# Ten destination pairs instead of nine summed by fetched rows in a graph-network kernel

## The chip, the cores and the metric

The kernel runs on one core of one Trainium2 chip. The metric is the device time of one execution in microseconds (us). Engines are named TensorE (PE in the profile, its weight loads PEld), VectorE (DVE), ScalarE (ACT), GpSimd (POOL) and SyncE (SP). A profiled execution has a span, from the first to the last instruction, and a time of its own that also holds what lies around the span.

## The reference, cut to what matters

There are 12500 nodes of 64 features and 212500 edges (100000 drawn edges in both directions and one loop per node), sorted by destination. Two layers run over them, each with a residual and a layer norm:

```
x = layernorm(x + gcn_layer(x, edges))        # two graph convolutions, elu between, softmax behind
x = layernorm(x + message_layer(x, edges))    # MLP per message, sum at the destination, MLP on [x, sum]
sum over edges:  out[dst] += h[src]           # three times in all: twice in the first layer, once in the second
```

The message MLP depends on the source alone, so the kernel runs it per node and sums its result over the edges. What costs time are three sums over the same edges, each of 64 features per node. The scaling by node degrees in the convolutions is a product with a vector before and behind a sum.

## The kernel before, in words

Nodes are laid out in 98 blocks of 128 (`NB`), and two blocks of destinations make a pair of 256 (`DP`), 49 pairs in all (`NP`). The features to be summed are kept in `HL` as two float16 halves side by side, high and low part, 128 columns per block, so that a sum in float16 products is exact enough. An edge sum is done in one of two ways.

The first `ND` = 40 pairs are summed by counts. For a pair, a matrix in 8-bit floats tells for each source and each of the 256 destinations how many edges lead from one to the other. It is a tile of 128 x 98 x 256 bytes (3136 KB), and the sum is 98 matmuls of `HL` against it, accumulated in one bank of PSUM. ScalarE copies the sum out (`sums_t`), TensorE turns it back to nodes on rows and merges the two halves with one product (`merge_parts`, called a turn in this text), and VectorE takes it into `Hf` (a take).

The last `GP` = 9 pairs are summed by fetched rows. Their edges, from tile row `TILE_0` on, are cut into `BATCHES` = 77 batches of four tiles of 128 edges. For each tile GpSimd fetches 128 rows of the row table by an indirect DMA (`Gather.fetch`, L896 to L905; the fetch itself is L903). The row table is `HL` written to DRAM by ScalarE's queue (`Parts.scalar`, L767) in seven pieces. VectorE builds the one-hot of each edge's destination in a window of 128 columns (`Gather.hots`, L911), and TensorE multiplies rows and one-hots and adds them to a PSUM bank (`Gather.sum`, L941). A bank holds 512 destinations, two pairs; a tile's window may lie in two banks, and then gives two matmuls. `SLOPE`, `SHIFT` and `LEAD` tell where a tile's window begins. The row buffers form a ring of four batches (a fetch waits until the batch four before it has been summed), the one-hots a ring of two.

Order of work:

- `prepare` (L271) finds degrees and the parts of each edge's key, and the row numbers of all fetched tiles.
- `first_sum` (L953) makes the counts as it goes. For each pair, VectorE makes one-hots (`blocks`, `lows`, `keys`, in four rounds n), TensorE makes 64 count matmuls (k = 0 to 63) with the 98 sum matmuls of the pair before threaded between them, ScalarE evicts 32 times into `region` and also expands the next pair's columns (L1128 to L1135; VectorE begins a pair when the last of these is done). SyncE stores the counts to DRAM, since the later sums need them again. Batches of fetched rows are summed at k = 7 (`EARLY`, one) and k = 40 (`LATE`, the rest), from the second pair on, 77 spread over 39 pairs. Their one-hots are built in rounds n = 1 (the pair's later ones) and n = 2 (the first one of the next pair).
- `gcn_dense`, the dense part of the first layer.
- `later_sum` (L1227), the second sum. The counts come back from DRAM, one load per pair on SyncE's queue into a ring of three buffers (`load_pair`); the pair that was last in the buffer from the sum before goes first and needs no load. The loads of the second and third pair (t = 1 and 2) are issued at the head of the stage, later ones when a buffer is free. GpSimd waits for the whole table (`wait_table`) and then fetches. Batches of rows are summed behind the matmuls h = 24 and h = 73 of each pair from t = 3 on, two a pair; three are left over and come behind the last pair. The rest of the softmax and layer norm (`Finish`) runs on VectorE and ScalarE with each take.
- `mlp`, the message MLP, its buffers laid behind the first of the three counts buffers.
- `later_sum` again, the third sum, with plain takes.
- `mlp` a second time, and the stores of the result.

Order on each engine is the order of the program; waits are semaphores written out by hand. On TensorE the turns of a pair's sums, and of gathered pairs whose bank has become full, come behind the matmuls of the next pair.

Of the kernel before, what the change touches and what calls it, by code (L numbers as in the profile page):

```python
# [25 lines left out]
F32 = mybir.dt.float32  # L26
# [9 lines left out]
P = 128  # L36
# [4 lines left out]
NB = -(-NODES // P)  # L41
# [5 lines left out]
GROUPS = NBW * WB // P  # L47
GC = 5
# [10 lines left out]
PW = 2 * WB  # L59
GP = 9  # L60
ND = NP - GP
TABLE = ND * PW
GATHER_DST = ND * DP
TILE_0 = 1353
TB = 4
BATCHES = 77
GT = BATCHES * TB
TURN = 103
GW = P
SLOPE, SHIFT, LEAD = 1928, 8, 113  # L70
BANK = 512
# [105 lines left out]
def build(nc, a, out):  # L177
    with ExitStack() as ctx:
# [87 lines left out]
        before = sb("before", [P, P], F32)  # L266
        first = sb("first", [P, GROUPS], F32)
        less = sb("less", [P, 2, GROUPS], F32)
        trash = sb("trash", [P, 1], F32)

        def prepare():  # L271
# [40 lines left out]
            with nc.psum_tensor("ps_key", [P, 2, 2, 512], F32) as ps_key, \  # L312
# [3 lines left out]
                    nc.psum_tensor("ps_tile", [P, 512], F32) as ps_tile, \  # L316
                    nc.sbuf_tensor("rows_below", [P, GROUPS], F32) as rows_below, \
                    nc.sbuf_tensor("win_deg", [P, GROUPS * WN], BF16) as win_deg, \
                    nc.sbuf_tensor("run_16", [P, GROUPS, WN], BF16) as run_16, \
# [633 lines left out]
        def first_sum(parts):  # L953
# [6 lines left out]
            ROWS = NBW // WIDE  # L960
            FIRST, EARLY, LATE = 1, LAG - 1, 40
            with nc.psum_tensor("ps_cnt", [P, RING, DUO, 256], F32) as ps_cnt, \
# [57 lines left out]
                with nc.Block() as block:  # L1020
# [14 lines left out]
                    def _(dve):  # L1035
# [37 lines left out]
                        for j in range(ND):  # L1073
                            dve.wait_ge(cols_made, j + 1)
                            for n in range(PW // BATCH):
                                blocks(j, 2 * n)
                                lows(j, n)
                                blocks(j, 2 * n + 1)
                                keys(j, 2 * n)
                                keys(j, 2 * n + 1)  # L1080
                                if n == 0 and j >= 4:
                                    for e, q in gathered_events(j - 4)[1:]:
                                        take(e, ND + q)
                                if n == 1:
                                    if j >= 3:
                                        take(event(j - 3), j - 3)
                                    for m in batches(j)[1:]:
                                        gather.hots(dve, m)
                                if n == 2:
                                    if j >= 3:  # L1090
                                        for e, q in gathered_events(j - 3)[0:1]:
                                            take(e, ND + q)
                                    if j + 1 < ND:
                                        for m in batches(j + 1)[0:1]:
                                            gather.hots(dve, m)
                        for e, q in gathered_events(ND - 4)[1:]:
# [65 lines left out]
                    def _(pe):  # L1162
# [24 lines left out]
                        for j in range(ND):  # L1187
                            for k in range(PW):
# [14 lines left out]
                                if k == LAG - GAP and j >= 3:  # L1203
                                    turn(event(j - 3))
                                if k == EARLY:
                                    for m in batches(j)[0:1]:
                                        gather.sum(pe, m, free)
                                if k == LATE:
                                    for m in batches(j)[1:]:
                                        gather.sum(pe, m, free)  # L1210
# [16 lines left out]
        def later_sum(tag, nth, finish):  # L1227


            FIRST, PLACES = 3, (24, 73)  # L1230
            with nc.psum_tensor("ps_sum" + tag, [P, 2, 512], F32) as ps_sum, \
# [12 lines left out]
                def batches(t):  # L1244

                    done = [min(len(PLACES) * max(0, k - FIRST), BATCHES) for k in (t, t + 1)]
                    return range(done[0], done[1] if t < ND - 1 else BATCHES)

# [22 lines left out]
                with nc.Block() as block:  # L1271
                    @block.sync
                    def _(sp):
                        for t in range(1, ND):
                            if t >= 3:
                                sp.wait_ge(summed, t - 2)
                            load_pair(sp, order[t], t % 3, loaded)

# [6 lines left out]
                    def _(pe):  # L1285
# [10 lines left out]
                        for t in range(ND):  # L1296
                            if t:
                                pe.wait_ge(loaded[t % 3], 16 * (t // 3 + (t % 3 > 0)))
                            if t >= 2:
                                pe.wait_ge(copied, events(t - 2)[0][0] + 1)  # L1300
                            for h in range(NB):
                                if t == 0 and h % parts.CUT == 0:
                                    pe.wait_ge(parts.low_made, h // parts.CUT + 1)
                                mm = nc.tensor.matmul(ps_sum[:, t % 2, 0:DP], HL[:, h, :], counts8[t % 3][:, h, :],  # L1304
                                                      start=h == 0, stop=h == NB - 1)
                                if h == NB - 1:
                                    mm.then_inc(summed, 1)
                                if h in PLACES:
                                    k = PLACES.index(h)
                                    for m in batches(t)[k:k + 1]:  # L1310
                                        gather.sum(pe, m, free)
                            if t:
                                for e, _ in events(t - 1):
                                    turn(e)
                        for m in batches(ND - 1)[len(PLACES):]:
                            gather.sum(pe, m, free)
                        for e, _ in events(ND - 1):
# [25 lines left out]
                    def _(dve):  # L1343
# [12 lines left out]
                        parts.vector(dve)  # L1356
                        for m in batches(0):
                            gather.hots(dve, m)
                        for t in range(ND):
                            if t + 1 < ND:  # L1360
                                for m in batches(t + 1)[0:len(PLACES)]:
                                    gather.hots(dve, m)
                            if t:
                                for e, _ in events(t - 1):
                                    take(e)
                        for m in batches(ND - 1)[len(PLACES):]:
                            gather.hots(dve, m)
                        for e, _ in events(ND - 1):
# [255 lines left out]
        def mlp(tag, width, w1, w2, w3, hb, b3, last):  # L1624


            with nc.psum_tensor("ps_t" + tag, [P, 2, 512], F32) as ps_t, \
# [4 lines left out]
                bufs = [share((P, slots, width), (P, cols), (P, UN), (P, UN), (P, UB, F), (P, 4, UB),  # L1632
                              start=NB * DP + c * MLP_BYTES) for c in range(2)]
                into, into_t, hid_1, hid_2, res, sums = zip(*bufs)
# [264 lines left out]
```

## Time and profile before

| | us |
|---|---|
| median of 3 runs | 2167.35 (2162.83 to 2170.91) |
| profiled execution, its own time | 2169.61 |
| its span | 2167.7 |
| TensorE busy | 1917.6 (88%) |
| VectorE busy | 1201.5 (55%) |
| ScalarE busy | 923.8 (43%) |
| GpSimd busy | 1204.5 (56%) |
| prepare and what leads to the first sum, from the span's start | to 131.65 |
| first sum | to 872 |
| dense part of the first layer | to 979 |
| second sum | to 1497 |
| message MLP | to 1579 |
| third sum | to 2068 |
| last MLP and stores | to 2167.7 |

Busy times are unions of an engine's instructions. Matmuls are pipelined: one is recorded with some 270 ns though the next starts 110 ns later, so the spacing of starts is what one costs. An indirect DMA on GpSimd is recorded with the time that GpSimd spends on issuing it, not with its landing. "idle before <-releaser" names what ended the wait.

### The profile page before, as it was taken

The numbers are of one execution on the slowest core, as the hardware profiler recorded it, in microseconds if no ns is written. First come the engines' busy times: TensorE is split into PE (matmuls) and PEld (weight loads), VectorE is DVE, ScalarE is ACT, GpSimd is POOL, SyncE is SP. The second block draws the span as 40 slices with busy tenths as digits, with TensorE's granted clock in tenths as the row PEclk, the third lists the DMA queues.
The fourth block names the chain that finished last, engine by engine and source line by source line (L and its number), as shares of the span: only waits on it lengthen the run. The fifth ranks groups of instructions, "written<-read, shape, count | busy, mean of one in ns | idle before, by whom it ended". The sixth has DMA issues, their size and how long they took to land. (4 is left out here: it accounts for less than half of the span.)

```text
span 2167.7 us, 42804 instructions
## 1 busy us (share of the span) xinstructions
PE 1917.6 (88%) x17527; PEld 1685.9 (78%) x17527; DVE 1201.5 (55%) x2258; ACT 923.8 (43%) x1916; POOL 1204.5 (56%) x1007
## 2 busy tenths in 40 slices
PE   0149999999999999997999999995979999999997
PEld 0138888888888888686898989893668999999964
DVE  6789999999999996562334343435520010101058
ACT  6559999999999997551000000001310000000043
POOL 3257887788778661201766666661007666666610
PEclk9999999999999999988999999997999999999998
DMA  4334545444545544008677777750086777777502
GB/s 124 89 131 188 197 192 195 193 192 193 199 192 195 196 192 183 1 0 360 248 297 283 292 283 293 296 215 3 0 344 236 305 300 294 306 297 289 198 14 46
DMA packets 70772, 436.26 MB, mean 201 GB/s; under 512 B 32195, under 2 KB 36280, under 8 KB 55480
## 3 DMA queue, kind: packets, MB, share of 16 engines
q1 hardware_dynamic: 35992, 387.08, 45.4%
q0 software_dynamic: 31568, 36.89, 6.5%
q10 hardware_dynamic: 3024, 9.64, 1.1%
q8 instruction: 136, 2.23, 0.4%
q14 instruction: 52, 0.43, 0.1%
HBM read 292.25 MB, written 141.28 MB: 200 GB/s over the span
## 5 line engine op out<-in xcount | busy, mean ns | idle before, releaser
L903 POOL DMA_INDIRECT rows<-table_dram,row_idx x924 | 1136.3, 1230 | 601.8 <-issue 236.0
L1304 PE MATMUL ps_sum<-region,HL 128*128 128x256 fp8e4 x7840 | 903.2, 274 | 5.0 <-DVE HL L789 5.0
L1304 PEld LDWEIGHTS ps_sum<-region,HL 128*128 128x128 f16 x7840 | 766.4, 99 | 94.9 <-DVE HL L789 5.2
L1156 ACT ACTIVATE region<-ps_cnt 128x392 uint16<-128x392 f32 x1280 | 615.6, 515 | 67.3 <-PE ps_cnt L1194 55.4
L1173 PE MATMUL ps_out<-region,HL 128*128 128x256 fp8e4 x3920 | 641.5, 273 | 1.4 <-ACT sums_t L1110 1.4
L1194 PE MATMUL ps_cnt<-hot_k,hot_l 128*128 128x196 bf16 x2560 | 574.1, 250 | 51.8 <-DVE hot_k L1056 51.1
L1173 PEld LDWEIGHTS ps_out<-region,HL 128*128 128x128 f16 x3920 | 364.3, 98 | 30.3 <-issue 1.9
L1331 ACT ACTIVATE sums_t<-ps_sum 128x256 f32<-128x256 f32 x80 | 30.7, 383 | 790.9 <-PE ps_sum L1304 746.6
L911 DVE TENSOR_TENSOR hot_g<-rel,iota_k 128x512 f16<-128x512 f16 x231 | 97.2, 423 | 448.2 <-PE ps_g L941 447.0
L1194 PEld LDWEIGHTS ps_cnt<-hot_k,hot_l 128*128 128x128 bf16 x2560 | 252.9, 99 | 81.7 <-ACT region L1156 50.7
L1056 DVE TENSOR_TENSOR hot_k<-hot_b,weight 128x1600 bf16<-128x1600 bf16 x320 | 301.5, 982 | 0.0
L1044 DVE TENSOR_TENSOR hot_b<-block,iota_k 128x800 bf16<-128x800 f16 x320 | 181.6, 568 | 58.9 <-ACT weight L1135 58.9
L1067 DVE TENSOR_TENSOR hot_l<-soft,iota_k 128x2048 bf16<-128x2048 f16 x160 | 194.6, 1216 | 0.0
L941 PE MATMUL ps_g<-hot_g,rows 128*128 128x128 f16 (+7 forms) x1116 | 95.0, 212 | 10.8 <-DVE hot_g L911 10.8
L949 PE MATMUL ps_node<-merge,sums_t 128*128 128x64 f32 x588 | 84.6, 270 | 8.5 <-ACT sums_t L1331 7.4
L817 DVE COPY Hf<-ps_node 128x128 f32<-128x128 f32 x49 | 14.3, 292 | 136.3 <-PE ps_node L949 136.3
L941 PEld LDWEIGHTS ps_g<-hot_g,rows 128*128 128x128 f16 x1116 | 76.3, 98 | 16.6 <-issue 12.2
L949 PEld LDWEIGHTS ps_node<-merge,sums_t 128*128 128x128 f32 x588 | 78.3, 196 | 11.0 <-ACT sums_t L1331 8.0
L840 DVE TENSOR_TENSOR soft<-Hf,ps_node 128x128 f32<-128x128 f32 x49 | 14.1, 287 | 128.2 <-PE ps_node L949 127.8
L830 ACT ACTIVATE soft<-soft 128x128 f32<-128x128 f32 x49 | 15.2, 309 | 133.8 <-DVE soft L846 133.8
L1529 POOL TENSOR_TENSOR region<-Hf,dinv 128x448 f32 (+1 forms) x14 | 13.7, 983 | 99.5 <-PE ps_t L1576 52.8
L1595 PEld LDWEIGHTS ps_f<-w_fuse,region 128*128 128x128 f32 x392 | 51.5, 212 | 5.1 <-issue 1.9
(191 smaller groups left out, 1288.8 us busy)
## 6 DMA issues: line engine op xcount, KB each, us to landing
region<-counts_dram SPq DMA_DIRECT2D x78, 3136.0 KB, 10.7
counts_dram<-region SPq DMA_DIRECT2D x40, 3136.0 KB, 10.7
rows<-table_dram,row_idx POOLq DMA_INDIRECT x924
table_dram<-HL ACTq DMA_DIRECT2D x21, 448.0 KB, 15.2
out_dram<-X SPq DMA_DIRECT2D x13, 224.0 KB
region<-row_first_in SPq DMA_DIRECT2D x1, 832.0 KB, 4.4
region<-edge_rows_in,row_of POOLq DMA_INDIRECT x25, 3.7
region<-edge_rows_in SPq DMA_DIRECT2D x1, 309.0 KB
```

Of the source, the lines that this page charges most:

```text
L903: nc.gpsimd.indirect_dma_start(out=rows[:, TB * k + i, :], out_offset=None, in_=self.table, in_offset=bass.IndirectOffsetOnAxis(ap=row_idx ...
L911: nc.vector.tensor_tensor(hot_g[:, n % self.HOTS, :, :].rearrange("p t (s q) -> p t s q", q=WIDE), rel_4[:, TB * n:TB * n + TB, :].unsquee ...
L941: mm = nc.tensor.matmul(self.bank(b)[:, lo - BANK * b:up - BANK * b], rows[:, TB * k + i, :], hot_g[:, n % self.HOTS, i, lo - at:up - at], ...
L949: mm = nc.tensor.matmul(to[:, F * c:F * c + F], sums_t[:, P * c:P * c + P], merge[:, :], start=True, stop=True)
L1044: nc.vector.tensor_tensor(hot_b[:, at, :, :].rearrange("p w (s q) -> p w s q", q=WIDE), block_4[:, b, PART * part:PART * part + PART, :].u ...
L1056: nc.vector.tensor_tensor(hot_k[:, part_slot(j, part), :, :, :].rearrange("p w d (s q) -> p w d s q", q=WIDE), hot_b[:, part % (BATCH // P ...
L1067: nc.vector.tensor_tensor(hot_l[:, n % 2, :, :].rearrange("p w (s q) -> p w s q", q=WIDE), lo_4[:, b, own, :].unsqueeze(2).broadcast_to((P ...
L1156: nc.scalar.activation(duo_out(buffer(j), d), duo_in(d), ACT.Copy).then_inc(evicted, 1)
L1173: mm = nc.tensor.matmul(ps_out[:, 0:DP], HL[:, h, :], counts8[buffer(j)][:, h, :], start=h == 0, stop=h == NB - 1, skip_group_check=True)
L1194: mm = nc.tensor.matmul(ps_cnt[:, d % RING, k % DUO, 0:KEYS], hot_l[:, k // BATCH % 2, k % BATCH, :], hot_k[:, part_slot(j, k // PART), k ...
L1304: mm = nc.tensor.matmul(ps_sum[:, t % 2, 0:DP], HL[:, h, :], counts8[t % 3][:, h, :], start=h == 0, stop=h == NB - 1)
L1595: mm = nc.tensor.matmul(ps_f[:, F * k:F * k + F], neg[c][:, m, place(k):place(k) + P], w_fuse[:, m, :], start=m == 0, stop=m == 1)
```

## The change

One pair moves from counts to fetched rows (40 and 9 become 39 and 10), with the tile constants that belong to it: 86 batches. The batches of the first sum are put at k = 7, 28 and 46, at most one at each place; those of the later sums at h = 16, 49 and 82, from t = 2 on, spread evenly so that none is left behind the last pair. One-hots are built to match: in the first sum the next pair's first batch in round n = 3, in the later sums a pair's third batch at the head of its own round. In the later sums SyncE waits for the row table before it issues the load of t = 2. As 39 pairs leave another buffer filled at the end than 40 do, the later sums number their buffers by `slot(t)`, and the MLP's buffers begin at the first counts buffer. Two small tensors (`first`, `less`) are given to `prepare` alone.

```diff
-GP = 9
+GP = 10
 ND = NP - GP
-TABLE = ND * PW
+TABLE = -(-ND * PW // (GC * P)) * GC * P
-TILE_0 = 1353
+TILE_0 = 1317
 TB = 4
-BATCHES = 77
+BATCHES = 86
 GT = BATCHES * TB
-TURN = 103
+TURN = 115
-SLOPE, SHIFT, LEAD = 1928, 8, 113
+SLOPE, SHIFT, LEAD = 1928, 8, 128
...
 def first_sum(parts):
-            FIRST, EARLY, LATE = 1, LAG - 1, 40
+            FIRST, PLACES = 1, (LAG - 1, 28, 46)
...
                                 if n == 1:
                                     if j >= 3:
                                         take(event(j - 3), j - 3)
-                                    for m in batches(j)[1:]:
+                                    for m in batches(j)[1:2]:
                                         gather.hots(dve, m)
                                 if n == 2:
+                                    for m in batches(j)[2:3]:
+                                        gather.hots(dve, m)
                                     if j >= 3:
                                         for e, q in gathered_events(j - 3)[0:1]:
                                             take(e, ND + q)
-                                    if j + 1 < ND:
-                                        for m in batches(j + 1)[0:1]:
-                                            gather.hots(dve, m)
+                                if n == 3 and j + 1 < ND:
+                                    for m in batches(j + 1)[0:1]:
+                                        gather.hots(dve, m)
...
-                                if k == EARLY:
-                                    for m in batches(j)[0:1]:
-                                        gather.sum(pe, m, free)
-                                if k == LATE:
-                                    for m in batches(j)[1:]:
+                                if k in PLACES:
+                                    for m in batches(j)[PLACES.index(k):PLACES.index(k) + 1]:
                                         gather.sum(pe, m, free)
...
 def later_sum(tag, nth, finish):
-            FIRST, PLACES = 3, (24, 73)
+            FIRST, PLACES = 2, (16, 49, 82)
...
                 def batches(t):
 
-                    done = [min(len(PLACES) * max(0, k - FIRST), BATCHES) for k in (t, t + 1)]
-                    return range(done[0], done[1] if t < ND - 1 else BATCHES)
+                    done = [BATCHES * max(0, k - FIRST) // (ND - FIRST) for k in (t, t + 1)]
+                    return range(*done)
+
+                def slot(t):
+
+                    return (t + (nth - 1) * (ND - 1)) % 3
...
                         for t in range(1, ND):
+                            if t == 2:
+                                parts.wait_table(sp)
                             if t >= 3:
                                 sp.wait_ge(summed, t - 2)
-                            load_pair(sp, order[t], t % 3, loaded)
+                            load_pair(sp, order[t], slot(t), loaded)
...
-                        for m in batches(ND - 1)[len(PLACES):]:
-                            gather.sum(pe, m, free)
                         for e, _ in events(ND - 1):
                             turn(e)
...
                         parts.vector(dve)
-                        for m in batches(0):
-                            gather.hots(dve, m)
                         for t in range(ND):
+                            for m in batches(t)[2:]:
+                                gather.hots(dve, m)
                             if t + 1 < ND:
-                                for m in batches(t + 1)[0:len(PLACES)]:
+                                for m in batches(t + 1)[0:2]:
                                     gather.hots(dve, m)
                             if t:
                                 for e, _ in events(t - 1):
                                     take(e)
-                        for m in batches(ND - 1)[len(PLACES):]:
-                            gather.hots(dve, m)
...
 def mlp(tag, width, w1, w2, w3, hb, b3, last):
-                              start=NB * DP + c * MLP_BYTES) for c in range(2)]
+                              start=c * MLP_BYTES) for c in range(2)]
```

## Rows read from the trace of the kernel before

**Rows 1.** First sum by windows: stretch, its length, busy us (instructions), clock, DMA.
```profile
core 0: us, PE busy (x) PEld busy (x) DVE busy (x) ACT busy (x) POOL busy (x), PEclk, DMA share, GB/s
131.65:872.00 740.35, 697.57 (x7053) 636.86 (x7053) 664.12 (x926) 658.60 (x1485) 547.47 (x309) 1.00 0.48 189
```

**Rows 2.** Timeline of VectorE, two pairs begin in the first sum: start, us, instruction.
```profile
436.36 0.58 DVE L1044 TENSOR_TENSOR hot_b<-block,iota_k 128x800 bf16<-128x800 f16 x1 [1.33 <-ACT weight L1135]
...
454.29 0.57 DVE L1044 TENSOR_TENSOR hot_b<-block,iota_k 128x800 bf16<-128x800 f16 x1 [1.33 <-ACT weight L1135]
```

**Rows 3.** Timeline of ScalarE where the pair of 454.29 begins.
```profile
453.86 0.40 ACT L1135 ACTIVATE weight<-signT 128x256 bf16<-128x256 bf16 x1
...
458.20 1.43 ACT L1156 ACTIVATE region<-ps_cnt 128x392 uint16<-128x392 f32 x3 [1.15 <-PE ps_cnt L1194]
```

**Rows 4.** Timeline of GpSimd in two pairs of the first sum.
```profile
454.09 0.95 POOL L903 DMA_INDIRECT rows<-table_dram,row_idx  x1 [0.30 <-issue]
...
463.32 8.39 POOL L903 DMA_INDIRECT rows<-table_dram,row_idx  x1 [0.30 <-issue]
...
563.79 1.13 POOL L903 DMA_INDIRECT rows<-table_dram,row_idx  x1 [0.30 <-issue]
...
580.36 0.95 POOL L903 DMA_INDIRECT rows<-table_dram,row_idx  x1 [0.30 <-issue]
```

**Rows 5.** Line L903 within 125 to 880: ns min/median/max, starts; waits in us, times.
```profile
L903 POOL DMA_INDIRECT rows<-table_dram,row_idx x308: 940/1311/11556, 131.6 to 823.9; - x154
...
  PE ps_g L941: 59.9, 23
```

**Rows 6.** Timeline of TensorE, one pair of the second sum.
```profile
1053.48 2.89 PE L1304 MATMUL ps_sum<-region,HL 128*128 128x256 fp8e4 x25
...
1056.43 5.51 PE L1304 MATMUL ps_sum<-region,HL 128*128 128x256 fp8e4 x49
...
1065.02 2.89 PE L1304 MATMUL ps_sum<-region,HL 128*128 128x256 fp8e4 x25
```

**Rows 7.** Timeline of TensorE where the later sums begin.
```profile
1018.39 2.89 PE L1304 MATMUL ps_sum<-region,HL 128*128 128x256 fp8e4 x25
1030.95 0.61 PE L937 MATMUL ps_g<-HL,zero_w 128*128 128x512 f16 x1 [9.66 <-DMA rows<-table_dram,row_idx]
...
1041.94 2.89 PE L1304 MATMUL ps_sum<-region,HL 128*128 128x256 fp8e4 x25
...
1630.10 0.61 PE L937 MATMUL ps_g<-HL,zero_w 128*128 128x512 f16 x1 [8.63 <-DMA rows<-table_dram,row_idx]
```

**Rows 8.** Windows of 4 us at the second sum's begin.
```profile
1016.00:1020.00 4.00, 4.00 (x39) 3.64 (x38) 1.27 (x5) 0.39 (x1) 0.00 (x0) 1.00 1.09 402
...
1028.00:1032.00 4.00, 1.05 (x7) 0.72 (x8) 0.00 (x0) 0.00 (x0) 2.89 (x4) 0.50 0.18 48
```

**Rows 9.** Timeline of GpSimd, first and 33rd fetch of the second sum.
```profile
1022.02 1.04 POOL L903 DMA_INDIRECT rows<-table_dram,row_idx  x1 [83.47 <-DMA table_dram<-HL]
...
1062.21 0.94 POOL L903 DMA_INDIRECT rows<-table_dram,row_idx  x1 [0.30 <-PE ps_g L941]
```

**Rows 10.** Timeline of ScalarE: the table's first piece in the first two sums.
```profile
122.04 0.35 ACTq L767 DMA_DIRECT2D table_dram<-HL  x1
...
983.88 0.34 ACTq L767 DMA_DIRECT2D table_dram<-HL  x1
```

**Rows 11.** DMA issues, from the page: KB each, median us to landing.
```profile
region<-counts_dram SPq DMA_DIRECT2D x78, 3136.0 KB, 10.7
```

**Rows 12.** Timeline of VectorE, the second sum's tail: two takes begin, the last operation.
```profile
1471.42 0.29 DVE L840 TENSOR_TENSOR soft<-Hf,ps_node 128x128 f32<-128x128 f32 x1 [7.69 <-PE ps_node L949]
...
1475.37 0.29 DVE L840 TENSOR_TENSOR soft<-Hf,ps_node 128x128 f32<-128x128 f32 x1
...
1496.61 0.29 DVE L862 TENSOR_REDUCE stat<-soft 128x2 f32<-128x128 f32 x1
```

**Rows 13.** Timeline of TensorE, the third sum's tail.
```profile
2061.96 1.66 PE L949 MATMUL ps_node<-merge,sums_t 128*128 128x64 f32 x12
```

**Rows 14.** Timeline of VectorE, the third sum's last take.
```profile
2067.44 0.29 DVE L817 COPY Hf<-ps_node 128x128 f32<-128x128 f32 x1 [0.57 <-PE ps_node L949]
```

More of the change, by code:

```diff
@@ L266, in build @@
         before = sb("before", [P, P], F32)
-        first = sb("first", [P, GROUPS], F32)
-        less = sb("less", [P, 2, GROUPS], F32)
         trash = sb("trash", [P, 1], F32)
@@ L317, in prepare @@
                     nc.sbuf_tensor("rows_below", [P, GROUPS], F32) as rows_below, \
+                    nc.sbuf_tensor("first", [P, GROUPS], F32) as first, \
+                    nc.sbuf_tensor("less", [P, 2, GROUPS], F32) as less, \
                     nc.sbuf_tensor("win_deg", [P, GROUPS * WN], BF16) as win_deg, \
@@ L1297, in _ @@
                             if t:
-                                pe.wait_ge(loaded[t % 3], 16 * (t // 3 + (t % 3 > 0)))
+                                pe.wait_ge(loaded[slot(t)], 16 * (t // 3 + (t % 3 > 0)))
                             if t >= 2:
@@ L1303, in _ @@
                                     pe.wait_ge(parts.low_made, h // parts.CUT + 1)
-                                mm = nc.tensor.matmul(ps_sum[:, t % 2, 0:DP], HL[:, h, :], counts8[t % 3][:, h, :],
+                                mm = nc.tensor.matmul(ps_sum[:, t % 2, 0:DP], HL[:, h, :], counts8[slot(t)][:, h, :],
                                                       start=h == 0, stop=h == NB - 1)
```

## The prediction

> **What bounds the kernel now.** I read the busy time by stretches first, then the timeline of each engine inside one pair of the first sum, then TensorE at the start, in the middle and at the end of the later sums, and last who held the row fetches. The three sums fill most of the span; what stands between them is not touched.
>
> In the first sum no engine is full: of 740 us TensorE is busy 698, VectorE 664, ScalarE 659 [rows 1]. A pair takes 17.93 us, the distance of the two VectorE rows [rows 2], and each begins behind a wait of 1.33 us for ScalarE's weight expansion. That expansion ends at 454.26, VectorE starts at 454.29, and ScalarE itself, done with the old pair, stands 1.15 us until the new pair's first counts come at 458.20 [rows 3]. So the pair is a loop: ScalarE's first 26 evictions, its last expansion, VectorE's first one-hots, TensorE, ScalarE again. VectorE has 1.33 us of slack per pair and TensorE about 1 us.
>
> The row fetches run beside it on GpSimd, unevenly. Undisturbed ones come every 1.25 us (32 of them from 1022.02 to 1062.21 in a later sum [rows 9]). In the first sum I see two cycles. In one, twelve start from 563.79 to 580.36, all inside one pair. In the other, seven start from 454.09 to 463.32, and the seventh stays 8.39 us, until VectorE stands still at its pair's end [rows 4]; then it repeats. The 308 fetches start from 131.6 to 823.9, with 59.9 us of waiting for free row buffers among them [rows 5]. Without that wait this is (823.9 + 1.5 - 131.6 - 59.9) / 308 = 2.06 us each.
>
> In the later sums TensorE sets the pace. A pair with two batches takes 1065.02 - 1053.48 = 11.54 us; 49 matmuls take 5.51, so 0.109 each, 25 of them 2.73, and what is left of 1056.43 - 1053.48 is 0.22 for a batch [rows 6]. A pair without batches is then 11.1. Each later sum also has one hole: at the first batch TensorE waits 9.66 (second sum) and 8.63 us (third) for fetched rows [rows 7]. From 1018.39 to 1041.94 one pair takes 23.55, which is 12.0 over the normal one; 2.35 of this is more than the wait, and the granted clock stands at 0.50 (1.2 GHz) in that stretch [rows 8]. The third sum then loses about 8.63 + 2.35 = 11.0. The rows are late because the row table is: its first piece is issued at 983.88, fetching starts at 1022.02, 38 us on [rows 9, 10]; the DMA engines are full meanwhile (share 1.09, 402 GB/s [rows 8]). In the first sum, with no counts load beside it, the same took 131.6 - 122.04 = 9.6 us [rows 5, 10].
>
> **The change part by part.** The sum is made against the profiled execution's own 2169.6 us (span 2167.7 and 1.9 around it), which is 2.3 above the median shown.
>
> *One pair less in the first sum*: 40 become 39, -17.9 [rows 2]. Its counts write goes too, off the path. At the end one more gathered pair has to be merged, added and turned: +1, from three turns in 1.66 us with a copy and an add between [rows 13].
>
> *More batches in the first sum*: 86 over 38 pairs, 2.26 a pair instead of 1.97. TensorE pays 0.22 each, under its 1 us of slack. VectorE's hot builds of the next pair's first batch move behind the last one-hots, into the 1.33 us wait; a third build fits as well. Cost nothing; without that cover it would be 9 x 0.22 = 2 us.
>
> *Whether rows come in time in the first sum* is the open cost. 344 fetches at 2.06 us need 708 us. The last batch's place is 46 of 64 steps into the last pair, which starts near 131.6 + 38 x 18 = 816 (17.93, and a little more where a full bank is merged) and so comes to it at about 829; from 131.6 that leaves 697. Shortage 11 us. From below it is nothing: at twelve a pair there are 456 places for 344 fetches. From above: at seven a pair only 266 of 344 come, and 78 have to be issued while everything stands, at 1.25 [rows 9], 98 us. I take 11, since the mean of rows 5 holds both cycles of rows 4 as they mixed here. A third batch shortens VectorE's pause every fourth pair, which should break the seven-cycle rather than feed it.
>
> The Trainium skill speaks against this part: "SBUF — State Buffer", section "SBUF: two separate sides", says that VectorE in a two-port mode and GpSimd share a port pair as an exclusive lock, and that a DMA issued from GpSimd starves while VectorE holds it. The trace goes further than one instruction: the 8.39 us of rows 4 span some ten of VectorE's. By that rule every fetch is exposed, and the result is the first rival below.
>
> *One pair less in each later sum*: -11.1; nine batches more: 9 x 0.22 = +2.0 each [rows 6].
>
> *The third counts load behind the table.* 38 us at 402 GB/s are 15.3 MB, nearly five tables of 3.2 MB: four counts loads of 3136 KB [rows 11] went beside it. Now it is one. Alone the table took 9.6 us; with a whole load beside it 6.4 MB at 402 GB/s take 16 [rows 8, 10]. So fetching starts between 993.5 and 1000, not at 1022, and the first batch's rows are there some 9 us later (1030.95 - 1022.02 [rows 7, 9]), ahead of its place in t = 2, at 1009. The hole goes: -12.0 and -11.0. What is late next is the held load: from its issue 10.7 us to landing [rows 11], so 1004 to 1011, and TensorE would begin t = 2 at 1018.39 - 11.1 = 1007.3. Wait 0 to 3.4; I take 1 in each sum, and 12 (the old hole, clock included) as far end. Queued behind it on SyncE is only t = 3's load, which then follows at once and has 11.5 us.
>
> *Spread batches.* GpSimd needs 86 x 4 x 1.256 = 432 us [rows 9]. TensorE took from 1041.94 to 1471.42 for 36 pairs, 11.93 a pair with its stops at full banks [rows 7, 12]; 37 such pairs and 12 more batches take 444. So supply keeps up by 12 us and by its earlier start; I cost it at nothing (if fetches were 5% slower, up to 10 us a sum).
>
> *The tail of the second sum.* From 1471.42 to 1496.90 VectorE does five takes of 3.95 us, with three trailing batches between them, and the last centring [rows 12]. Afterwards no batch trails and four takes are left (two counted, two gathered pairs): 4 x 3.95 + 2.4 (8 of a take's 13 operations) = 18.2 instead of 25.5, -7.3. *Of the third*: from 2061.96 to 2067.73, 5.8 [rows 13, 14]; four short turns with nothing between take about 3, so -2.8.
>
> The moved tensors and dense-stage buffers cost nothing: the same bytes elsewhere. The wider row-number table adds under 0.3 us.
>
> Sum: first sum -17.9 + 1 + 11 = -5.9; second -11.1 + 2.0 - 12.0 + 1 - 7.3 = -27.4; third -11.1 + 2.0 - 11.0 + 1 - 2.8 = -21.9. Together -55.2: 2114.4 on the profiled scale, 2112 on the median's.
>
> **The rivals.** (1) *VectorE starves the fetches.* The first sum stays in the seven-cycle, TensorE stands for rows about 98 us: 2112 + 87 = 2199, slower. For it: eighteen of the 40 pairs hold a fetch of over 8 us like that of rows 4, and need rises from 7.9 to 9.05 a pair. Against it: once TensorE stands VectorE stands too, the fetch gets through and the cycle breaks; the twelve-cycle more than pays back. It decides from 66 us of standing (17.9 - 1 + 27.4 + 21.9). Between it and the forecast, 30 to 66 us of standing give 2131 to 2167.
> (2) *The counts wait takes the place of the row wait.* If t = 2's load lands some 10 us late, each later sum keeps nearly the old hole: 2112 + 2 x 11 = 2134. For it: 10.7 is a median beside row fetches. Against: the engines have nothing else then.
> (3) *Rows are never short*: 2112 - 11 = 2101. For it: the ring hides four batches, and in the first sum before TensorE never waits for rows, though the seven-cycle of rows 4 lasts up to seven pairs.
>
> **How the numbers follow.** Forecast 0.60 (own range 2100 to 2128, which is standing of 0 to 25 us and waits at t = 2 of 0 to 3.4), rival 3 0.15, rival 2 0.10, the stretch between 0.08, rival 1 0.07. Range 2098 to 2140. A measurement of this kernel can tell about 0.5%, 11 us: faster than 2156.5 are the forecast, rivals 2 and 3 and most of the stretch, 0.90; same 0.04; slower 0.06.
>
> **What would show it.** Right: 39 pairs at 17.93 us; TensorE without a hole over 4 us in the later sums; fetching some 14 us behind the table's first piece; no row build after the last counted pair. Wrong: TensorE waiting for fetched rows in the first sum (sum of these waits over 25 us), a wait for counts at t = 2 over 4 us with the clock at 0.50 behind it, or row waits late in the later sums.

## The result: 18 us faster, a third of what was forecast

The changed kernel takes 2149.67 us in the median of four runs (2143.60 to 2151.88), the kernel before 2167.69 beside it: a ratio of 0.9916, 95% interval 0.9902 to 0.9930. Forecast were 2112 us and a range of 2098 to 2140; the time is above it. The profiled execution took 2151.88 us with a span of 2150.1.

| stretch (us) | before | after | change | forecast |
|---|---|---|---|---|
| first sum, from its first one-hots to the dense part | 741.3 | 749.4 | +8.1 | -5.9 |
| dense part of the first layer | 112.0 | 115.0 | +3.0 | 0 |
| second sum to the MLP's first matmul | 516.7 | 501.6 | -15.1 | -27.4 |
| message MLP | 83.0 | 82.6 | -0.4 | 0 |
| third sum to the last MLP's first matmul | 485.2 | 472.7 | -12.5 | -21.9 |
| last MLP and stores | 98.9 | 97.6 | -1.3 | 0 |

The dense part's 3 us are no part of the change: in eleven of the twelve other profiles below that run this code it takes 111 to 112 us, in one 115.

**The first sum.** First its window, then the fetch line (as [rows 1] and [rows 5]):

```profile
core 0: us, PE busy (x) PEld busy (x) DVE busy (x) ACT busy (x) POOL busy (x), PEclk, DMA share, GB/s
131.09:880.54 749.45, 692.13 (x6927) 629.53 (x6927) 653.68 (x917) 642.73 (x1449) 586.54 (x345) 0.99 0.48 184
```

```profile
L903 POOL DMA_INDIRECT rows<-table_dram,row_idx x344: 940/1272/11552, 132.2 to 837.5; - x172
...
  PE ps_g L941: 16.8, 5
...
  PEld ps_g L941: 16.3, 7
  PE ps_g L941: 14.6, 5
```

GpSimd now waits only 16.8 us for free row buffers (59.9 before), and the last two lines are new: TensorE waits for rows, where before there was no such wait. The two lines must not be added: at five places the matmul (PE, 14.6 us) and its weight load (PEld) wait for the same rows, and the two other waits of the weight loads are 0.16 us each. So TensorE stands in five places, 1.4, 2.7, 5.5, 2.1 and 2.9 us long, 14.6 us in all. One of them in the timelines of GpSimd, TensorE and VectorE:

```profile
561.91 8.71 POOL L903 DMA_INDIRECT rows<-table_dram,row_idx  x1 [0.30 <-issue]
...
580.34 0.94 POOL L903 DMA_INDIRECT rows<-table_dram,row_idx  x1 [0.30 <-issue]
...
586.58 0.95 POOL L903 DMA_INDIRECT rows<-table_dram,row_idx  x1 [0.30 <-issue]
```

```profile
582.36 0.61 PE L941 MATMUL ps_g<-hot_g,rows 128*128 128x98 f16 x8 [5.46 <-DMA rows<-table_dram,row_idx]
```

```profile
586.66 1.23 DVE L1067 TENSOR_TENSOR hot_l<-soft,iota_k 128x2048 bf16<-128x2048 f16 x1 [6.43 <-PE ps_cnt L1196]
```

Three pairs with seven fetches each went before (the fetch of 561.91 is the third of over 8 us in a row). Then the ring has no batch left that is ready, TensorE stands, VectorE stands behind it, and while VectorE stands the fetches come every 1.25 us, eighteen in this pair, which takes 25.8 us instead of 17.9.

That is 7.8 us more for 5.5 us of waiting. The windows of 4 us behind the stands of 5.5, 2.1 and 2.9 us have a granted clock of 0.57 to 0.63, so mostly the 1.2 GHz level; behind the other two stands it stays at 1.00:

```profile
584.00:588.00 4.00, 4.00 (x28) 3.26 (x27) 1.34 (x2) 2.40 (x7) 3.00 (x4) 0.63 0.13 25
720.00:724.00 4.00, 4.00 (x28) 3.10 (x28) 2.00 (x3) 1.72 (x4) 3.39 (x3) 0.57 0.09 16
744.00:748.00 4.00, 4.00 (x27) 3.20 (x25) 2.73 (x4) 2.28 (x6) 3.20 (x3) 0.58 0.11 21
748.00:752.00 4.00, 4.00 (x43) 3.73 (x41) 1.53 (x3) 4.00 (x11) 3.09 (x4) 1.00 0.16 25
```

In the first three TensorE is busy throughout, with 27 or 28 matmuls; in the fourth, at 1.00, it has 43.

**The start of the later sums.** ScalarE issues the table's first piece at 995.55; the first fetch and TensorE (answering to [rows 7 and 9]):

```profile
1011.42 0.98 POOL L903 DMA_INDIRECT rows<-table_dram,row_idx  x1 [63.50 <-DMA table_dram<-HL]
...
1020.20 0.94 POOL L903 DMA_INDIRECT rows<-table_dram,row_idx  x1 [0.30 <-issue]
```

```profile
1021.87 2.03 PE L1309 MATMUL ps_sum<-region,HL 128*128 128x256 fp8e4 x17 [2.20 <-DMA region<-counts_dram]
...
1024.04 0.39 PE L941 MATMUL ps_g<-hot_g,rows 128*128 128x128 f16 x4
...
1030.98 0.61 PE L941 MATMUL ps_g<-hot_g,rows 128*128 128x128 f16 x4 [2.95 <-DMA rows<-table_dram,row_idx]
...
1038.35 1.91 PE L1309 MATMUL ps_sum<-region,HL 128*128 128x256 fp8e4 x16
...
1606.94 3.26 PE L1309 MATMUL ps_sum<-region,HL 128*128 128x256 fp8e4 x17 [3.35 <-DMA region<-counts_dram]
...
1617.28 0.40 PE L941 MATMUL ps_g<-hot_g,rows 128*128 128x128 f16 x4 [2.61 <-DMA rows<-table_dram,row_idx]
...
1624.81 2.02 PE L1309 MATMUL ps_sum<-region,HL 128*128 128x256 fp8e4 x17
```

Fetching starts 15.9 us behind the table's first piece (38 before; forecast some 14). But the hole is not gone. TensorE is ready for t = 2 at 1021.87 - 2.20 = 1019.67 and begins t = 3 at 1038.35: 18.68 us, 7.1 more than a pair of 11.54. In the third sum it is 1624.81 - 1603.59 = 21.22, 9.7 more. The waits make 5.2 and 6.0 of it. The rest goes with the clock: 0.84 and 0.74 granted over two windows of the second sum and 0.63 over one of the third, so in part at the 1.2 GHz level (17 matmuls take 3.26 us at 1606.94 and 2.03 us at 1021.87):

```profile
1028.00:1032.00 4.00, 1.05 (x8) 0.86 (x8) 0.37 (x1) 0.00 (x0) 3.09 (x4) 0.84 1.01 413
1032.00:1036.00 4.00, 4.00 (x30) 3.18 (x28) 0.05 (x1) 0.00 (x0) 3.08 (x4) 0.74 1.00 409
...
1608.00:1612.00 4.00, 4.00 (x26) 2.98 (x25) 0.42 (x1) 0.00 (x0) 3.09 (x4) 0.63 1.00 412
```

**Full banks and tails.** When a bank is full, TensorE turns three sums in a row and waits for ScalarE:

```profile
1154.47 1.00 PE L949 MATMUL ps_node<-merge,sums_t 128*128 128x64 f32 x8
1157.32 0.66 PE L949 MATMUL ps_node<-merge,sums_t 128*128 128x64 f32 x4 [1.84 <-ACT sums_t L1334]
...
1474.63 1.29 PE L949 MATMUL ps_node<-merge,sums_t 128*128 128x64 f32 x8
```

Such pairs take 14.5 to 16.4 us in the second sum (15.9 in the mean) and 12.6 to 12.9 in the third, some 4.4 and 1.1 over their neighbours of 11.5 to 11.8. Ten pairs fill four banks before the tail, nine fill three: one more stop in each sum, which the forecast did not have. The tails came as forecast: from TensorE's turns at 1474.63 to the MLP's first matmul 22.6 us instead of 29.8 (-7.3, forecast -7.3), in the third sum 3.8 instead of 6.8 (-3.0, forecast -2.8).

### The profile page after: what moved, and what is told of

Read it like the earlier page. It is cut to its first block and busy times, and to the rows that moved or that the text cites. A ratio compares the mean times of both kernels' runs of the same rounds, so it can differ in the third digit from the quotient of the medians.

```text
span 2150.1 us, 42386 instructions
## 1 busy us (share of the span) xinstructions
PE 1895.8 (88%) x17277; PEld 1663.3 (77%) x17277; DVE 1196.0 (56%) x2265; ACT 907.5 (42%) x1880; POOL 1315.1 (61%) x1115
## 5 line engine op out<-in xcount | busy, mean ns | idle before, releaser
L903 POOL DMA_INDIRECT rows<-table_dram,row_idx x1032 | 1246.6, 1208 | 468.6 <-issue 304.6
L1309 PE MATMUL ps_sum<-region,HL 128*128 128x256 fp8e4 x7644 | 888.0, 275 | 10.6 <-DMA region<-counts_dram 5.5
L1309 PEld LDWEIGHTS ps_sum<-region,HL 128*128 128x128 f16 x7644 | 747.3, 99 | 98.2 <-DMA region<-counts_dram 5.8
L1158 ACT ACTIVATE region<-ps_cnt 128x392 uint16<-128x392 f32 x1248 | 600.1, 514 | 89.9 <-PE ps_cnt L1196 78.5
L1175 PE MATMUL ps_out<-region,HL 128*128 128x256 fp8e4 x3822 | 631.8, 274 | 1.6 <-ACT sums_t L1112 1.6
L1196 PE MATMUL ps_cnt<-hot_k,hot_l 128*128 128x196 bf16 x2496 | 564.6, 252 | 49.7 <-DVE hot_k L1056 49.7
L911 DVE TENSOR_TENSOR hot_g<-rel,iota_k 128x512 f16<-128x512 f16 x258 | 108.9, 424 | 329.3 <-PE ps_g L941 327.9
L941 PE MATMUL ps_g<-hot_g,rows 128*128 128x128 f16 (+9 forms) x1224 | 105.7, 213 | 20.2 <-DMA rows<-table_dram,row_idx 20.2
L941 PEld LDWEIGHTS ps_g<-hot_g,rows 128*128 128x128 f16 x1224 | 84.8, 98 | 29.4 <-DMA rows<-table_dram,row_idx 22.4
L1680 POOL COPY X<-region 128x448 f32 (+1 forms) x14 | 8.1, 582 | 85.6 <-DVE region L1755 85.6
```

What stands on the lines that cost most here:

```text
L903: nc.gpsimd.indirect_dma_start(out=rows[:, TB * k + i, :], out_offset=None, in_=self.table, in_offset=bass.IndirectOffsetOnAxis(ap=row_idx ...
L911: nc.vector.tensor_tensor(hot_g[:, n % self.HOTS, :, :].rearrange("p t (s q) -> p t s q", q=WIDE), rel_4[:, TB * n:TB * n + TB, :].unsquee ...
L941: mm = nc.tensor.matmul(self.bank(b)[:, lo - BANK * b:up - BANK * b], rows[:, TB * k + i, :], hot_g[:, n % self.HOTS, i, lo - at:up - at], ...
L1158: nc.scalar.activation(duo_out(buffer(j), d), duo_in(d), ACT.Copy).then_inc(evicted, 1)
L1175: mm = nc.tensor.matmul(ps_out[:, 0:DP], HL[:, h, :], counts8[buffer(j)][:, h, :], start=h == 0, stop=h == NB - 1, skip_group_check=True)
L1196: mm = nc.tensor.matmul(ps_cnt[:, d % RING, k % DUO, 0:KEYS], hot_l[:, k // BATCH % 2, k % BATCH, :], hot_k[:, part_slot(j, k // PART), k ...
```

## The experiments

Each was timed in three rounds beside the kernel before, whose medians there were 2164 to 2167. "Standing" is TensorE waiting for rows. Lengths of single stretches are read from one profiled execution of each run.

**1. Three fetches of four in the first sum.**

```diff
-                    for i in range(TB):
+                    for i in range(TB - (self.nth == 0 and n >= self.RING)):
```

(and the count of landings that TensorE waits for, lowered to match)

> Changed kernel, but in the first sum only three of each batch's four row fetches are issued from the fifth batch on (262 fetches instead of 344); TensorE and VectorE do the same work on old rows, so the sums of the gathered pairs are not the reference's. Theory 'rows are short': even at seven fetches a pair 39 pairs bring 266, so TensorE's waits for rows go and the first sum (749 us from its first pair to the dense part) falls by 22 to 27 us; total about 2125. Rival 'the work grew' (the third batch, its one-hots, the merges of five banks cost the time, not the rows): the first sum stays within 5 us of 749, total 2145 to 2150.

2124.06 us (ratio 0.9811, 0.9788 to 0.9833). The first sum is 726.84 us, 22.6 less, and in its fetch line nobody waits for rows; GpSimd waits for the ring instead:

```profile
L904 POOL DMA_INDIRECT rows<-table_dram,row_idx x262: 940/1314/11550, 131.1 to 811.1; - x131
...
  PE ps_g L942: 124.3, 54
```

So the missing rows cost 22.6 us, though TensorE's waits for them are only 14.6. Pair by pair, the five pairs with such a wait are 21.0 us longer than the same pairs here: 14.6 is the waiting, 0.4 is the rest of the two pairs behind whose waits the clock stays at 1.00, and 6.0 is the rest of the three behind whose waits it falls. Without all this the first sum is 14.5 below the one before; forecast for the pair and the end's turn were 16.9.

**2. A ring of six batches.**

```diff
-            RING, HOTS = 4, 2
+            RING, HOTS = 6, 2
```

> Changed kernel with a ring of six row batches instead of four; room for it comes from five weights that are loaded in the dense part instead of at the start. Theory 'the ring is too short to bridge a run of the seven-fetch cycle' (in the mean the fetches would be fast enough): the pairs of over 20 us go, standing for rows falls from some 25 to under 10 us, total 2130 to 2137. Rival 'the fetches are too few in all' (344 of them at 2.03 us plus their waits fill the stage): a longer ring changes the standing by under 5 us, total 2145 to 2150. The later sums change by under 2 us each by either.

2133.65 us (0.9863, 0.9834 to 0.9892): first sum 734.88, 6.5 us of standing, two long pairs (21.0 and 20.9 us) left. Of the 22.6 us, 14.6 were then a matter of bridging, not of too few fetches in all; in another profile with the same first sum (experiment 8) it is 738.89, so 11 to 15. The third sum gains 4.0 us as well, more than was expected.

**3. The later sums' first batch one pair later.**

```diff
-            FIRST, PLACES = 2, (16, 49, 82)
+            FIRST, PLACES = 3, (16, 49, 82)
```

> Changed kernel with the later sums' first batch in pair t = 3 instead of 2 (FIRST = 3; 86 batches over 36 pairs, all else as it is). Theory 'the first rows are late behind two counts loads': the row wait of 3 us and the slow-clock stretch behind it go, the counts wait at t = 2 (2.2 and 3.3 us) stays; 4 to 6 us less in each later sum, total about 2140. Rival 'the DMA engines are full to about 40 us into the sum, whatever waits': the wait moves to the counts of t = 3 or to the rows there, each later sum within 2 us, total 2147 to 2151. Second rival 'supply at 2.39 batches a pair falls behind': row waits at the end, slower.

2141.34 us (0.9887, 0.9862 to 0.9912), 8.3 less than the changed kernel. TensorE in the second sum:

```profile
1019.26 10.87 PE L1309 MATMUL ps_sum<-region,HL 128*128 128x256 fp8e4 x98 [2.54 <-DMA region<-counts_dram]
...
1032.43 0.39 PE L941 MATMUL ps_g<-hot_g,rows 128*128 128x128 f16 x4
```

The row wait and the slow stretch at the head are gone, the wait for counts stays. Second sum 495.98 (-5.6), third 469.89 (-2.8). The third gains less because the second rival comes true there in small: TensorE waits for rows at 1820.61 (0.95 us) and 1961.36 (1.79 us), where the changed kernel has no such wait.

**4. The kernel before with the wait alone.**

```diff
                         for t in range(1, ND):
+                            if t == 2:
+                                parts.wait_table(sp)
```

> The kernel before with one line more: the wait for the row table ahead of the load of t = 2 in the later sums. Nothing else is changed. Theory 'the table's delay made the holes': fetching starts some 16 us after the sum's first matmul instead of 38, the holes of 12.0 and 11.5 us at t = 3 go and a counts wait of 2 to 3.5 us at t = 2 comes; total 2150 (-17). Rival 'the wait takes the hole's place': the two later sums keep 8 to 11 us of holes, total 2160 to 2166.

2149.46 us (0.9924, 0.9904 to 0.9944): as fast as the whole change. First sum 741.52, second 509.31 (-7.4), third 475.83 (-9.4).

```profile
1006.54 12.54 PE L1306 MATMUL ps_sum<-region,HL 128*128 128x256 fp8e4 x98 [2.45 <-DMA region<-counts_dram]
...
1022.25 0.39 PE L941 MATMUL ps_g<-hot_g,rows 128*128 128x128 f16 x4
```

**5. Nine pairs with the rest of the change.**

```diff
-GP = 10
+GP = 9
```

(and the constants and the place of the MLP's buffers that belong to it)

> The changed kernel's schedule with nine pairs by rows and 40 by counts, as before (77 batches; the places, the spread, the one-hots' order and the wait for the table stay). Says what the tenth pair itself brings. Theory 'the pair pays only in the later sums, and the first sum gives it back': the first sum is 741 us as before, the later ones 4.7 and 8 us longer than in the changed kernel (11.1 for the pair, less 2.0 for nine batches and 4.4 and 1.1 for one more stop at a full bank); total 2151 to 2157, so the pair is worth some 5 us, not the 30 and more of the prediction. Rival 'the pair is worth a full 17.9 + 2 x 9 us and something else in the schedule lost it': total 2170 to 2185.

2149.70 us (0.9927, 0.9902 to 0.9953), below both. In this schedule the tenth pair is worth nothing that these runs can tell: 1.6 and 3.6 us less in the later sums, 4.5 more in the first (here 744.99, with 4.4 us of standing; the new places call for rows sooner, but 26 fetches of over 8 us, against 18 in the kernel before, may have their part in it). What nine pairs would take with the cures of experiment 8 no run shows.

**6. 32-bit work on VectorE in the first sum.**

```diff
+                                if n != 1:
+                                    nc.vector.tensor_tensor(idle, stack[:, 0:32], stack[:, 0:32], ALU.add)
```

(`idle` is a small tile of its own)

> Changed kernel; in the first sum VectorE does one small 32-bit add (128 x 32, its result is used by nothing) behind the one-hots of three of a pair's four rounds (the fourth has a take, 32-bit as well). 23 of the 25 row fetches of over 4 us in the changed kernel begin 0.17 to 0.20 us after a hot_l build begins, and end only when VectorE does a take or stands. Theory 'a fetch that misses its place stays until VectorE does something other than the 16-bit builds': no fetch stays over about 4.5 us, ten or more go in every pair, standing for rows under 5 us, first sum 725 to 732 us instead of 749, total 2127 to 2134. Rival 'only standing of about a microsecond frees it': fetches of 8.4 us remain, seven a pair in those pairs, first sum 745 to 752, total 2145 to 2152. Second rival 'VectorE has no room': pairs grow by the adds, some 0.5 us each, first sum longer.

2134.58 us (0.9862, 0.9836 to 0.9888), first sum 727.89; yet not as the theory said. Eight fetches of 8.6 to 8.9 us are left. Two pairs, GpSimd first, then VectorE:

```profile
264.19 8.59 POOL L904 DMA_INDIRECT rows<-table_dram,row_idx  x1 [0.31 <-issue]
...
464.36 4.17 POOL L904 DMA_INDIRECT rows<-table_dram,row_idx  x1 [0.30 <-issue]
468.84 3.73 POOL L904 DMA_INDIRECT rows<-table_dram,row_idx  x1 [0.30 <-issue]
```

```profile
267.43 0.19 DVE L1083 TENSOR_TENSOR idle<-stack 128x32 f32<-128x32 f32 x1
...
467.60 0.20 DVE L1083 TENSOR_TENSOR idle<-stack 128x32 f32<-128x32 f32 x1
```

The fetch of 464.36 ends 0.93 us behind the add, that of 264.19 passes the same add and stays. An add frees a fetch in some pairs and not in others. No run puts a 16-bit operation of the same length in the add's place, so whether it is the 32 bits that count, or only one operation more, is not shown.

**7. Does it matter where a fetch begins?** One byte set by GpSimd ahead of each fetch; two bytes; one byte and a wait for it. Shown is the third.

```diff
+                            nc.gpsimd.memset(idle[0:1, 0:1], 0).then_inc(idled, 1)
+                            pool.wait_ge(idled, t + 1)
```

> Changed kernel; in the first sum GpSimd sets one byte that nothing uses ahead of each row fetch, which only moves the fetch a little later against VectorE's builds. Theory 'phase': a fetch is held when it begins 0.17 to 0.20 us after a hot_l build begins, and it begins there because the fetch before it ends 0.36 us into a hot_b build and 0.30 us lie between; fetches that begin at 0.22 us or later took 1.8 us or less. Moved by 0.05 us or more, few are held: not over 5 of 344 over 4 us (25 in the changed kernel), standing for rows under 5 us, first sum 725 to 732 us, total 2125 to 2133. Rival 'they are caught in another place': 15 or more fetches over 4 us, at another offset, first sum 738 to 752, total 2140 to 2152. Second rival 'the byte itself waits for VectorE': more than 2 us a fetch in the mean, first sum over 752, slower than the changed kernel.

2151.51 us (0.9939, 0.9916 to 0.9962); first sum 755.46, 34 fetches over 4 us. The gap stayed at 0.30 us, so the theory of phase was not tested. The first sum is 6 us longer than without the byte, as in the next two runs; why, stays open.

> With one byte set ahead of each fetch the gap between two fetches stayed at 0.30 us (0.04 + 0.09 + 0.17), so the fetches had not moved at all. Now two bytes are set, the gap should be 0.43 us, and a fetch that began 0.18 us into a hot_l build now begins 0.31 us into it, where fetches of the changed kernel took about 1.7 us. Theory 'phase': 5 fetches or fewer over 4 us, first sum 725 to 735 us, total 2125 to 2135. Rival 'caught in another place': 15 or more over 4 us at another offset, first sum 740 to 760, total 2142 to 2156.

2152.97 us (0.9937, 0.9915 to 0.9960), and the gap 0.30 us again.

> One byte set ahead of each fetch, and GpSimd waits until it is set. (With one and with two bytes and no wait the gap between fetches stayed at 0.30 us, so nothing was tested.) The gap should now be 0.35 us or more. Theory 'phase': fetches then begin past the place 0.17 to 0.20 us into a hot_l build; 5 or fewer over 4 us, first sum 725 to 735 us, total 2125 to 2135. Rival 'caught in any case': 15 or more fetches over 4 us, first sum 740 to 765, total 2142 to 2158. If the gap stays at 0.30 us this tells nothing again.

2152.10 us (0.9939, 0.9917 to 0.9961); first sum 754.69, 26 fetches over 4 us. GpSimd, then VectorE:

```profile
207.91 1.44 POOL L907 DMA_INDIRECT rows<-table_dram,row_idx  x1 [0.27 <-POOL idle L905]
209.36 0.09 POOL L905 MEMSET idle<- 1x1 uint8 x1
209.72 8.66 POOL L907 DMA_INDIRECT rows<-table_dram,row_idx  x1 [0.27 <-POOL idle L905]
```

```profile
209.48 1.22 DVE L1071 TENSOR_TENSOR hot_l<-soft,iota_k 128x2048 bf16<-128x2048 f16 x1
```

The held fetch now begins 0.24 us into the build instead of 0.18 and is held all the same. The theory of phase falls. (The changed kernel spoke against it already: of its 26 fetches over 4 us three begin 0.52, 0.53 and 1.27 us into a `hot_l` build.)

> The same with the later sums' first batch in t = 3. By the theory of phase 2117 to 2125 (8.3 us less than without it, as in the run that changed only this); by the first rival 2131 to 2144; by the second over 2144.

2148.99 us: above the first rival's range and in the second's, 7.7 over the same kernel without the byte.

> The same with the ring of six row batches and the later sums' first batch in t = 3. By 'phase' 2112 to 2120; by the rival 2126 to 2136, as without the byte (2131.6).

2134.36 us, as the rival has it.

**8. Cures together.** The diffs are those of 2, 3 and 6.

> Changed kernel with both the ring of six row batches and the later sums' first batch in t = 3. If the two causes are apart (rows short in the first sum, rows late at the head of the later ones), the gains add: 16.0 and 8.3 us, total 2125 (2121 to 2130). If both are one and the same (the longer ring also carries the later sums' start), the total stays at 2131 to 2134.

2131.57 us (0.9856, 0.9826 to 0.9886), in the second case's range and 1.6 above the first's. Yet the profile has the later sums' gains (497.02 and 464.23), so they are not carried by the ring alone; its first sum is 738.89.

> Changed kernel with the small 32-bit adds in the first sum and the later sums' first batch in t = 3. Theory 'VectorE's unbroken 16-bit builds hold the fetches': 18 to 22 us from the first, 8.3 from the second, total 2119 to 2125. If only standing frees a held fetch: 2138 to 2144.

2127.20 us (0.9821, 0.9790 to 0.9852), 2 us above the range; the first sum here is 737.19. First sums of one code differ between profiles (727.89 and 737.19 with the adds, 734.88 and 738.89 with the ring), as the runs of the seven-cycle fall differently.

All three:

> Changed kernel with the ring of six row batches, the later sums' first batch in t = 3, and the small 32-bit adds of VectorE in the first sum. If what is lost is rows in the first sum and late rows at the head of the later ones, nothing of the standing for rows is left in the first sum (726 to 730 us), the second sum takes 496, the third 464 to 468: total 2113 to 2122, which is what the prediction asked of the change itself. If the three overlap, 2124 to 2132.

2116.07 us (ratio 0.9781, 0.9745 to 0.9817), faster than both kernels and near the 2112 forecast for the change alone. Second sum 494.51, third 464.21; the first, 734.37, is above what was expected, with two stands of 5.5 us in all left. No fetch is over 4.3 us, though 39 are over 4:

```profile
L898 POOL DMA_INDIRECT rows<-table_dram,row_idx x344: 940/1314/4259, 129.6 to 824.9; - x172
```

## Why the prediction was wrong

*One pair less, more batches, the tails, the table's start*: these terms held to 1 to 3 us.

*"Whether rows come in time in the first sum"* is the first step that failed: 22.6 us, not 11. It was worked out as a shortage over the whole stage from the mean of 2.06 us a fetch. But the last fetch went out at 837.5, and its batch's matmuls ran at 858.6; in the mean the rows were nearly there. What counts is a run of seven-fetch pairs against a ring of four batches. Need is 9.05 a pair, so each such pair takes two fetches' rows more out of the ring than come in. A ring that is not full when such a run begins is empty after three pairs, as behind the fetch of 561.91; each of TensorE's five stands makes its pair 1.6 to 7.8 us longer. Experiments 1 and 2 show both halves. Before, with 7.9 a pair, the same runs were just bridged; at the closest place, behind seven fetches of over 8 us in a row, a batch is summed 5.95 us after its last fetch has ended:

```profile
517.51 8.39 POOL L903 DMA_INDIRECT rows<-table_dram,row_idx  x1 [0.30 <-issue]
```

```profile
531.85 0.39 PE L941 MATMUL ps_g<-hot_g,rows 128*128 128x128 f16 x4
```

The waiting itself, 14.6 us, is 3.6 over the 11. The term put the clock behind it at nothing, although the prediction counts it in the holes of the later sums (2.35 us beyond the wait); here 6.0 us went with it. So none of the signs of being wrong came (waits of over 25 us, a wait for counts of over 4), and still the time was above the range. The claim that a third batch breaks the cycle was wrong: 26 fetches over 4 us, 24 before. The time lies in the stretch between forecast and first rival, but its condition, 30 to 66 us of standing, did not come. By itself this term gives some 2124, inside the forecast's own range; with the two below it the time goes past 2140. (That range is narrower than its own ends give: 25 us of standing and 3.4 at both t = 2 make 2131, not 2128.)

*"The third counts load behind the table"* is the second: -12.0 + 1 and -11.0 + 1 became -4.9 and -1.3. The wait did what it should, but the same change moves the first batch from t = 3 to t = 2, and I priced only that batch. It was there: its matmuls run at 1024.04 without a wait. It is the pair's second batch that came late in both sums (2.95 and 2.61 us). I gave the rows 9 us to land as in [rows 7 and 9], beside counts loads that were done when the rows landed (share 0.18 in the window from 1028 in [rows 8]). Here the loads of t = 2 and 3 are released within 0.4 us of the first fetch; the second batch's last fetch (1020.20) landed 10.8 us later at a DMA share of 1.0, where before the first batch's last landed 5.1 us later, at 1030.95:

```profile
1025.86 0.94 POOL L903 DMA_INDIRECT rows<-table_dram,row_idx  x1 [0.30 <-issue]
```

Experiment 3 takes back half of it, experiment 4 shows the wait's worth by itself: 17 us. Rival 2 had the right place (a wait for counts of 2.2 and 3.3 us) with too large a price.

*One more full bank*, +4.4 and +1.1, is the third: it was missing from the sum though its stops stood in the pace I took (11.93 against 11.54).

Together, in the profiled execution: first sum 14.0 above its forecast (11.6 for the rows, 2.4 that no run explains), holes 14.8, banks 5.5, and 3.0 in the dense part, which eleven of twelve other profiles of it do not have; 37.3 of the 37.5 us (2151.9 against 2114.4). All three cures together come to 2116, but with a longer ring and the adds, so by another way than the prediction's.

The fetches inside VectorE's builds take 1.0 to 1.8 us in most cases, stay 8.4 us in others, and where 32-bit adds stand between the builds the first sum is 12 to 22 us shorter (experiments 6 and 8), though one add freed a fetch and the same add did not free another. The Trainium skill, "SBUF — State Buffer", section "SBUF: two separate sides", has VectorE in a two-port mode and GpSimd exclude each other for one instruction, by which GpSimd's descriptors starve. The same section says that `tensor_tensor` has no two-port mode and, with both inputs in SBUF, contends with GpSimd's reads alone. All the builds here are TENSOR_TENSOR ([rows 2]), so the prediction's step from that rule to "every fetch is exposed" does not follow from its two-port half, and the page does not say that a fetch is such a read. The trace has fetches held all the same, over ten VectorE instructions and not one, and in the same builds others that are not held; which are held neither the rule nor a run here tells. That stays open.

## What to carry to other kernels

Where a supply alternates between two rates, compare the longest slow run with the buffer, not the mean with the need. When a change moves a consumer earlier and its supply earlier too, price the supply with the traffic that it will meet there, and price every use of it, not only the first. A wait can cost more than its length: look at the granted clock behind it. And try the one-line part alone first: here a single wait gave all that the whole change gave.

## What the runs showed of the hardware

- Behind TensorE's waits for rows of 5.5, 2.1 and 2.9 us in the changed kernel's first sum, windows of 4 us have a granted clock of 0.63, 0.57 and 0.58; these pairs are together 6.0 us longer than their waits explain. Behind waits of 1.4 and 2.7 us it stays at 1.00, and the pairs are 0.4 us longer.
- 21 of the changed kernel's 26 fetches over 4 us begin 9.0 to 9.1 us into a pair, at the third round's `hot_l` build, and 18 of the kernel before's 24 stay 8.38 us or longer; moved by 0.06 us they are held as well.
- Setting one byte (0.09 us) or two ahead of a fetch does not lengthen GpSimd's gap of 0.30 us between fetches; waiting for the byte makes it 0.36.
